# Attention and a routed FFN on one core: the zeroing of the sorted rows tied to another load, and a new order for all engines

**Trace summary.** How to read it: one execution, slowest core, us unless ns; L and a number is a source line. 1 busy time by engine, 2 the same in 40 slices (tenths; PEclk the granted TensorE clock), 3 DMA queues, 4 the chain that set the end, 5 groups by cost and what they waited for, 6 DMA issues and landing times.

```text
span 257.2 us, 6807 instructions
## 1 busy us (share of the span) xinstructions
PE 217.0 (84%) x2418; PEld 165.9 (65%) x2418; DVE 175.3 (68%) x441; ACT 149.8 (58%) x333; POOL 153.4 (60%) x224
## 2 busy tenths in 40 slices
PE   7897899999899699499930498897976979899994
PEld 5452367878687376375720487786966867677774
DVE  6898989987968978978840165552634436547885
ACT  2789974649868477247620134453633545968883
POOL 7175255807205989998989008778789986560000
PEclk9799999999999999979995589999999999999999
DMA  6980500013990010101111492465634210009652
GB/s 189 299 235 5 163 0 4 3 40 90 218 175 28 22 45 31 34 31 43 33 43 41 106 190 68 113 117 126 115 85 109 67 43 27 30 31 270 173 158 61
DMA packets 41345, 23.55 MB, mean 92 GB/s; under 512 B 12472, under 2 KB 39136, under 8 KB 41312
## 3 DMA queue, kind: packets, MB, share of 16 engines
q1 hardware_dynamic: 38704, 18.28, 30.1%
q0 software_dynamic: 2272, 4.69, 5.8%
q10 hardware_dynamic: 336, 0.14, 0.2%
HBM read 11.17 MB, written 9.38 MB: 80 GB/s over the span
## 4 chain that ended last, share of the span: by engine, by line
PE 35%; POOL 25%; issue 18%; DVE 7%; DMA 6%; ACT 5%; SPq 2%; POOLq 1%; DVEq 0%; ACTq 0%
POOL sorted_x L676 11%; POOL idle L663 7%; DMA sorted_x<-zero 4%; PE psum L1424 3%; PE psum L1422 3%; PE psum L1423 3%; PE psum L1290 2%; POOL x_sb L637 2%; DVE h_lo L1010 2%; PE psum L1291 2%; PE psum L1292 2%; PE psum L1350 2%; PE psum L1449 2%; PE psum L1450 2%; PE psum L1341 2%
## 5 line engine op out<-in xcount | busy, mean ns | idle before, releaser
L1010 DVE SCALAR_TENSOR_TENSOR h_lo<-psum,h_hi 128x512 f16<-128x512 f32 x39 | 26.5, 689 | 47.7 <-ACT h_hi L1157 29.0
L685 POOL DMA_INDIRECT sorted_y<-xn x39 | 37.8, 969 | 26.9 <-ACT xn L1165 20.2
L1157 ACT ACTIVATE h_hi<-psum 128x512 f16<-128x512 f32 x39 | 23.0, 599 | 49.9 <-PE psum L1424 45.6
L902 DVE TENSOR_TENSOR p_lo<-p_sb,p_hi 128x512 f16<-128x512 f32 (+3 forms) x56 | 38.3, 699 | 14.1 <-ACT p_sb L1042 10.9
L1036 ACT ACTIVATE p_hi<-psum 128x512 f16<-128x512 f32 (+3 forms) x56 | 30.2, 542 | 25.8 <-PE psum L1341 16.7
L676 POOL DMA_INDIRECT sorted_x<-xr,pos x32 | 33.2, 1036 | 18.7 <-issue 18.7
L1042 ACT ACTIVATE p_sb<-psum 128x512 f32<-128x512 f32 (+1 forms) x80 | 41.8, 532 | 3.5 <-PE psum L1292 2.9
L663 POOL MEMSET idle<- 1x600 f32 x71 | 41.7, 587 | 0.0
L1422 PE MATMUL psum<-v_full,w_hl 128*128 128x128 f16 x156 | 29.5, 226 | 14.2 <-DMA v_full<-sorted_x 14.0
L887 DVE TENSOR_REDUCE row_max<-psum 128x1 f32<-128x512 f32 x48 | 31.7, 684 | 3.3 <-PE psum L1267 2.0
L1267 PE MATMUL psum<-kT_hi,qT_hi 128*128 128x512 f16 (+3 forms) x80 | 25.6, 359 | 6.7 <-DVE row_max L883 3.4
(11 more groups left out here) (191 smaller groups left out, 547.7 us busy)
## 6 DMA issues: line engine op xcount, KB each, us to landing
w_raw<-in_L_ffn_w SPq DMA_DIRECT2D x16, 256.0 KB, 4.1
xn<-sorted_x SPq DMA_DIRECT2D x8, 260.0 KB, 4.4
x_sb<-in_L_attn_input_data SPq DMA_DIRECT2D x8, 256.0 KB, 5.5
xn<-sorted_y SPq DMA_DIRECT2D x8, 256.0 KB, 5.1
sorted_x<-zero SPq DMA_DIRECT2D x3, 650.0 KB, 10.3
out<-x_sb SPq DMA_DIRECT2D x6, 256.0 KB, 2.6
sorted_y<-xn POOLq DMA_INDIRECT x39
sorted_x<-zero SPq DMA_DIRECT2D x1, 585.0 KB, 11.1
```

The costliest lines, as they stand in the source:

```text
L685: pool.indirect_dma_start(out=sorted_y[:, :], out_offset=bass.IndirectOffsetOnAxis(ap=tokens, axis=0), in_=xs[:, t % SLOTS, 0:P], in_offse ...
L902: v.tensor_tensor(p_lo[:, u, off:GW], p_sb[:, u, off:GW], p_hi[:, u, off:GW], ALU.subtract).then_inc(s_plo, 1)
```

**Starting point.**

| what | value |
|---|---|
| times of three runs | 255.21, 257.63, 260.71 us |
| the profiled execution's own time | 259.0 us |
| its span | 257.2 us |
| TensorE (PE) busy | 217.0 us, 84% |
| VectorE (DVE) busy | 175.3 us, 68% |
| ScalarE (ACT) busy | 149.8 us, 58% |
| GpSimd (POOL) busy | 153.4 us, 60% |
| chain that ended last, by engine | PE 35%, POOL 25%, issue 18%, DVE 7%, DMA 6%, ACT 5% |

**Reference program.**

```python
x = L0_attn_input_data                        # (2, 2048, 128) float32
xn = _layernorm(x, axis=-1)
x = x + attn(xn, qk, ov) + ffn(xn, ...)

# attn: causal, D = 128
scores = einsum('bsd,de,bte->bst', xn, qk, xn) / SCALE      # masked below the diagonal
return einsum('bst,btd,de->bse', softmax(scores), xn, ov)

# ffn: 4096 tokens, E = 8 experts, F = 512, each token goes to one expert
eid = argmax(x @ centroids.T)
alpha = sigmoid(sum(x * centroids[eid]))
xln = layernorm(x) * ln_g[eid] + ln_b[eid]
ffn = relu(xln @ w1[eid] + b1[eid]) @ w2[eid] + b2[eid]     # written as a loop over e
out = x + alpha * ffn
```

**Patch.** SyncE walks through `ORDER` too, for the later weight loads. The zeroing (`clear_rows`) was issued at the job `W2l.4`, behind the load of the last W2; now it is issued at `W1.3`, behind the load of the last W1. `ORDER` is written anew for all engines: no job is added or dropped, and no operation changes. `MISC`, which writes the constants of the routing, on GpSimd, stands behind the first normalisation steps, and all 32 sends stand together on GpSimd, where `Vl.1`, `Vl.2`, `W2l.5` and `W2l.6` stood between them.

```diff
 ORDER = entries("""
-MISC VAR.0.1 VAR.1.2 WU LE.0.1 LE.1.2 C0 C1 C2 T.0 T.1 W1.0 W1.1 V.0 V.1 RN.0.1 RN.1.2 RN.2.3 BASE.0 BASE.1 BASE.2
...
-VAR.3.4 VAR.4.8 Ql.0 Ql.1 T.2 W1.2 W1.3 W2l.2 W2l.3 W2l.4 S.5 S.6 S.7 Vl.0 Tl.2 M.0.0.3.0 MR.0.0.3.0 M.0.0.2.0
...
-MR.0.3.3.2 X.17 V.2 CNT PL P.12 P.13 P.14 M.0.3.3.0 MR.0.3.3.0 SIG P.15 X.18 M.0.3.2.3 MR.0.3.2.3 X.19 M.0.3.2.2
...
-EH.24 EX.24 EH.25 EX.25 EH.26 EX.26 SC.0 SC.1 SC.2 SC.3 Vl.1 Vl.2 Vl.3 Sl.3 Sl.4 Vl.4 Vl.5 Vl.6 Vl.7 Ql.4 Ql.5 Sl.5
-Sl.6 Ql.6 QT.0.2.0 QT.0.2.1 SC.4 SC.5 SC.6 SC.7 SC.8 SC.9 SC.10 SC.11 W2l.5 W2l.6 SC.12 SC.13 SC.14 SC.15 SC.16 SC.17
-SC.18 SC.19 SC.20 SC.21 SC.22 SC.23 SC.24 SC.25 SC.26 SC.27 SC.28 SC.29 SC.30 SC.31 W2l.7 EH.27 EH.28 EX.27 EX.28
...
+LE.0.1 WU C0 C1 C2 VAR.0.1 VAR.1.2 BIASa LE.1.2 T.0 T.1 W1.0 W1.1 W1b.0 V.0 V.1 W1b.1 RN.0.1 RN.1.2 BASE.0 RN.2.3 MISC
...
+W1.2 W2l.0 W2l.1 W1.3 BASE.1 BASE.2 BASE.3 BASE.4 BASE.5 BASE.6 S.0 COL0 S.1 BASE.7 W2l.2 S.2 M.0.0.3.0 MR.0.0.3.0 T.2
...
+V.5 V.6 V.7 P.19 P.20 Q.4 Q.5 P.21 Q.6 X.22 M.1.0.0.0 X.23 X.24 P.22 P.23 S.3 S.4 W2l.3 W2l.4 Vl.0 Vl.1 S.5 S.6 S.7
+MR.0.3.0.1 RM.0.3 Vl.2 Sl.2 Vl.3 Vl.4 BLK Sl.3 Sl.4 Sl.5 Vl.5 Vl.6 Vl.7 Ql.4 QT.0.2.0 Ql.5 Ql.6 SC.0 SC.1 SC.2 SC.3
+SC.4 SC.5 SC.6 SC.7 SC.8 SC.9 SC.10 SC.11 SC.12 SC.13 SC.14 SC.15 SC.16 SC.17 SC.18 SC.19 SC.20 SC.21 SC.22 SC.23
+SC.24 SC.25 SC.26 SC.27 SC.28 SC.29 SC.30 SC.31 W2l.5 W2l.6 W2l.7 Qa.4 Qa.5 EX.22 Qa.6 EX.23 EH.24 EX.24 EH.25 EX.25
...
                 if job[0] == "W2l" and job[1] + RW < E:
                     load_w2(job[1] + RW)
-                if job == ("W2l", E - RW - 1):
+                if job == ("W1", E - RW1 - 1):
                     clear_rows()
```

More of the change, by code:

```diff
@@ L68 @@
 ORDER = entries("""
-MISC VAR.0.1 VAR.1.2 WU LE.0.1 LE.1.2 C0 C1 C2 T.0 T.1 W1.0 W1.1 V.0 V.1 RN.0.1 RN.1.2 RN.2.3 BASE.0 BASE.1 BASE.2
-RN.3.4 RN.4.8 W2l.0 W2l.1 COL0 BASE.3 BASE.4 BASE.5 BASE.6 BASE.7 S.0 S.1 S.2 S.3 S.4 W1b.0 W1b.1 Q.0 Q.1 C0a C1a C2a
-BIASa Ta.0 AE.0 Ta.1 AE.1 AE.2 AE.3 LE.2.3 W1h.0 W1h.1 Vf.0 Vf.1 AE.4 ROW.0.1 C1v C2v ROW.1.2 BIAS VAR.2.3 Tl.0 Tl.1
-VAR.3.4 VAR.4.8 Ql.0 Ql.1 T.2 W1.2 W1.3 W2l.2 W2l.3 W2l.4 S.5 S.6 S.7 Vl.0 Tl.2 M.0.0.3.0 MR.0.0.3.0 M.0.0.2.0
-MR.0.0.2.0 XA.2 W1l.0 Qa.0 Ta.2 W1l.1 Qa.1 M.0.0.0.0 MR.0.0.0.0 M.0.0.1.0 M.0.1.2.1 MR.0.0.1.0 RM.0.0 MR.0.1.2.1 W1b.2
@@ L84 @@
[L84 to L88, removed]
@@ L89 @@
-EH.24 EX.24 EH.25 EX.25 EH.26 EX.26 SC.0 SC.1 SC.2 SC.3 Vl.1 Vl.2 Vl.3 Sl.3 Sl.4 Vl.4 Vl.5 Vl.6 Vl.7 Ql.4 Ql.5 Sl.5
-Sl.6 Ql.6 QT.0.2.0 QT.0.2.1 SC.4 SC.5 SC.6 SC.7 SC.8 SC.9 SC.10 SC.11 W2l.5 W2l.6 SC.12 SC.13 SC.14 SC.15 SC.16 SC.17
-SC.18 SC.19 SC.20 SC.21 SC.22 SC.23 SC.24 SC.25 SC.26 SC.27 SC.28 SC.29 SC.30 SC.31 W2l.7 EH.27 EH.28 EX.27 EX.28
-EH.29 EX.29 EH.30 EH.31 EX.30 EX.31 EH.32 EX.32 EH.33 EX.33 EH.34 EX.34 EH.35 EX.35 SHa.1.0 EH.36 EX.36 EH.37 EX.37
-EH.38 EX.38 EH.39 EX.39 MR.1.0.3.0 MR.1.0.2.0 XL.24 XL.25 XL.26 M.1.0.1.0 M.1.0.0.0 M.1.1.1.1 P.26 PB.26 P.27 P.28
@@ new lines @@
+RN.3.4 RN.4.8 Q.0 Q.1 C0a C1a C2a AE.0 AE.1 Ta.0 Ta.1 AE.2 AE.3 W1h.0 LE.2.3 Vf.0 W1h.1 W1l.0 W1l.1 Vf.1 Qa.0 Qa.1
+XA.2 LE.3.4 AE.4 LE.4.8 BIAS ROW.0.1 C1v ROW.1.2 C2v Tl.0 VAR.2.3 Tl.1 VAR.3.4 VAR.4.8 Ql.0 Ql.1 M.0.0.2.0 MR.0.0.2.0
+W1.2 W2l.0 W2l.1 W1.3 BASE.1 BASE.2 BASE.3 BASE.4 BASE.5 BASE.6 S.0 COL0 S.1 BASE.7 W2l.2 S.2 M.0.0.3.0 MR.0.0.3.0 T.2
+M.0.0.1.0 MR.0.0.1.0 Tl.2 M.0.0.0.0 MR.0.0.0.0 RM.0.0 M.0.1.0.1 MR.0.1.0.1 M.0.1.3.0 MR.0.1.3.0 W1b.2 M.0.1.1.0
+MR.0.1.1.0 W1b.3 R2 M.0.1.2.0 MR.0.1.2.0 W1.4 M.0.1.1.1 MR.0.1.1.1 W1.5 Ta.2 W1h.2 W1h.3 AE.5 SH.0.0 ROW.4.8 M.0.1.2.1
@@ new lines @@
+MR.0.1.2.1 W2.0 W1l.2 W1l.3 W1l.4 W1l.5 XA.3 W2.1 M.0.1.0.0 MR.0.1.0.0 Q.2 X.0 X.1 X.2 M.0.1.3.1 MR.0.1.3.1 Ql.2
+SHa.0.0 W1h.4 R2a W1h.5 Qa.2 W2.2 EX.0 XA.5 EX.1 EX.2 W2.3 SHa.0.1 XA.7 M.0.2.0.1 RM.0.1 MR.0.2.0.1 P.0 M.0.2.3.1
+MR.0.2.3.1 M.0.2.2.1 MR.0.2.2.1 M.0.2.3.2 MR.0.2.3.2 R2n SH.0.1 P.1 M.0.2.1.1 MR.0.2.1.1 X.3 M.0.2.1.0 MR.0.2.1.0
+M.0.2.0.2 MR.0.2.0.2 X.4 X.5 M.0.2.0.0 MR.0.2.0.0 P.2 M.0.2.1.2 MR.0.2.1.2 M.0.2.2.0 MR.0.2.2.0 P.3 M.0.2.2.2
+MR.0.2.2.2 X.6 M.0.2.3.0 MR.0.2.3.0 RM.0.2 QT.0.0.0 Tl.3 Tl.4 Tl.5 QT.0.0.1 Tl.6 Tl.7 Ql.3 T.3 X.7 T.4 T.5 X.8 X.9 T.6
@@ new lines @@
+T.7 Q.3 P.4 M.0.3.2.0 MR.0.3.2.0 M.0.3.1.0 MR.0.3.1.0 P.5 M.0.3.1.1 MR.0.3.1.1 X.10 M.0.3.3.1 MR.0.3.3.1 Sl.0 CH.0
+AFF.0 AFF.1 P.6 M.0.3.3.2 MR.0.3.3.2 CH.1 P.7 SH.0.2 P.8 P.9 M.0.3.3.3 MR.0.3.3.3 M.0.3.0.3 MR.0.3.0.3 X.11 X.12
+M.0.3.0.2 MR.0.3.0.2 QT.0.1.0 QT.0.1.1 SIG P.10 P.11 V.2 CNT X.13 X.14 X.15 M.0.3.2.3 M.0.3.3.0 P.12 P.13 X.16 X.17 PL
+MR.0.3.2.3 MR.0.3.3.0 M.0.3.2.1 MR.0.3.2.1 M.0.3.1.3 MR.0.3.1.3 P.14 P.15 M.0.3.2.2 MR.0.3.2.2 M.0.3.0.0 MR.0.3.0.0
+Sl.1 P.16 M.0.3.1.2 MR.0.3.1.2 X.18 M.0.3.0.1 EX.3 EX.4 W2.4 EX.5 EX.6 Ta.3 Ta.4 Ta.5 Ta.6 Ta.7 Qa.3 Va.0 EX.7 EX.8
@@ new lines @@
+Sh.0 EX.9 EX.10 SHa.0.2 Sh.1 Sh.2 Va.1 Sh.3 EX.11 SGa EX.12 Vf.2 PICK Va.2 EX.13 EX.14 EX.15 EX.16 EX.17 Sh.4 EX.18
+Sh.5 EX.19 Sh.6 AE.6 AE.7 Va.3 Va.4 SHa.0.3 Va.5 Va.6 EX.20 EX.21 Va.7 Sh.7 X.19 X.20 X.21 V.3 V.4 P.17 SH.0.3 P.18
+V.5 V.6 V.7 P.19 P.20 Q.4 Q.5 P.21 Q.6 X.22 M.1.0.0.0 X.23 X.24 P.22 P.23 S.3 S.4 W2l.3 W2l.4 Vl.0 Vl.1 S.5 S.6 S.7
+MR.0.3.0.1 RM.0.3 Vl.2 Sl.2 Vl.3 Vl.4 BLK Sl.3 Sl.4 Sl.5 Vl.5 Vl.6 Vl.7 Ql.4 QT.0.2.0 Ql.5 Ql.6 SC.0 SC.1 SC.2 SC.3
+SC.4 SC.5 SC.6 SC.7 SC.8 SC.9 SC.10 SC.11 SC.12 SC.13 SC.14 SC.15 SC.16 SC.17 SC.18 SC.19 SC.20 SC.21 SC.22 SC.23
@@ new lines @@
+SC.24 SC.25 SC.26 SC.27 SC.28 SC.29 SC.30 SC.31 W2l.5 W2l.6 W2l.7 Qa.4 Qa.5 EX.22 Qa.6 EX.23 EH.24 EX.24 EH.25 EX.25
+EH.26 EX.26 EH.27 EX.27 EH.28 EX.28 EH.29 EX.29 W2.5 EH.30 EX.30 EH.31 EX.31 EH.32 EX.32 W2.6 EH.33 EX.33 SHa.1.0
+EH.34 EX.34 EH.35 EX.35 EH.36 EX.36 EH.37 EX.37 EH.38 EH.39 EX.38 EX.39 QT.0.2.1 X.25 X.26 X.27 XL.24 Sl.6 Sl.7 XL.25
+MR.1.0.0.0 M.1.0.3.0 MR.1.0.3.0 P.24 P.25 M.1.0.2.0 X.28 MR.1.0.2.0 M.1.0.1.0 X.29 M.1.1.2.1 MR.1.0.1.0 RM.1.0
+MR.1.1.2.1 XL.26 M.1.1.0.1 MR.1.1.0.1 PB.24 PB.25 M.1.1.0.0 MR.1.1.0.0 P.26 P.27 PB.26 M.1.1.1.1 MR.1.1.1.1 XL.27
@@ new lines @@
+XL.28 XL.29 M.1.1.3.0 MR.1.1.3.0 X.30 P.28 P.29 M.1.1.1.0 MR.1.1.1.0 PB.27 PB.28 PB.29 M.1.1.2.0 MR.1.1.2.0 X.31 X.32
+X.33 SH.1.0 XL.30 XL.31 XL.32 P.30 P.31 PB.30 M.1.1.3.1 MR.1.1.3.1 RM.1.1 XL.33 XL.34 XL.35 M.1.2.0.2 MR.1.2.0.2 PB.31
+P.32 X.34 X.35 PB.32 P.33 M.1.2.2.0 MR.1.2.2.0 X.36 P.34 PB.33 M.1.2.2.1 MR.1.2.2.1 M.1.2.1.2 PB.34 X.37 MR.1.2.1.2
+M.1.2.3.0 MR.1.2.3.0 P.35 P.36 X.38 M.1.2.3.2 PB.35 PB.36 X.39 X.40 P.37 P.38 P.39 PB.37 PB.38 PB.39 SH.1.1 W1.6 X.41
+X.42 P.40 PB.40 X.43 M.1.2.1.0 P.41 P.42 PB.41 X.44 XL.36 XL.37 XL.38 XL.39 MR.1.2.3.2 QT.0.3.0 QT.0.3.1 XL.40 XL.41
@@ new lines @@
+XL.42 XL.43 QT.1.0.0 MR.1.2.1.0 W1l.6 XL.44 QT.1.0.1 W1l.7 REG PB.42 W1.7 X.45 P.43 PB.43 M.1.2.3.1 MR.1.2.3.1 X.46
+X.47 P.44 PB.44 XL.45 XL.46 XL.47 M.1.2.0.1 MR.1.2.0.1 Ql.7 M.1.2.0.0 MR.1.2.0.0 Q.7 P.45 P.46 X.48 PB.45 PB.46
+M.1.2.2.2 MR.1.2.2.2 P.47 PB.47 X.49 X.50 X.51 XL.48 XL.49 XL.50 XL.51 QT.1.1.0 QT.1.1.1 EH.40 EX.40 W1h.6 EH.41 EH.42
+EX.41 SHa.1.1 EH.43 EX.42 EX.43 EH.44 EX.44 W1h.7 EH.45 EH.46 EX.45 EX.46 EH.47 EX.47 Qa.7 EH.48 EX.48 EH.49 EH.50
+EX.49 EX.50 EH.51 EX.51 W2.7 RE.0 RE.1 RE.2 RE.3 YS.0 RE.4 YS.1 RE.5 RE.6 RE.7 RE.8 YS.2 RE.9 RE.10 YS.3 YS.4 RE.11
@@ new lines @@
+RE.12 RE.13 RE.14 YS.5 YS.6 RE.15 RE.16 RE.17 RE.18 YS.7 YS.8 LO.0 LO.1 LO.2 M.1.2.1.1 MR.1.2.1.1 M.1.3.2.3 M.1.3.0.3
+P.48 PB.48 P.49 PB.49 P.50 PB.50 P.51 PB.51 RM.1.2 MR.1.3.0.3 MR.1.3.2.3 HI.0 HI.1 HI.2 OUT.0 OUT.1 HI.3 OUT.2 HI.4
+HI.5 LO.3 LO.4 M.1.3.2.2 MR.1.3.2.2 M.1.3.3.0 MR.1.3.3.0 OUT.3 OUT.4 LO.5 LO.6 LO.7 LO.8 LO.9 LO.10 M.1.3.0.1 HI.6
+HI.7 OUT.5 HI.8 OUT.6 HI.9 OUT.7 OUT.8 HI.10 HI.11 OUT.9 HI.12 MR.1.3.0.1 M.1.3.1.0 MR.1.3.1.0 LO.11 OUT.10 HI.13
+M.1.3.0.0 MR.1.3.0.0 M.1.3.1.3 LO.12 MR.1.3.1.3 OUT.11 HI.14 LO.13 LO.14 LO.15 LO.16 LO.17 LO.18 M.1.3.3.3 MR.1.3.3.3
@@ new lines @@
+M.1.3.2.0 MR.1.3.2.0 OUT.12 OUT.13 HI.15 OUT.14 M.1.3.3.1 HI.16 HI.17 OUT.15 HI.18 OUT.16 HI.19 OUT.17 HI.20 OUT.18
+HI.21 SH.1.2 OUT.19 HI.22 OUT.20 HI.23 OUT.21 HI.24 OUT.22 OUT.23 HI.25 OUT.24 LO.19 MR.1.3.3.1 LO.20 LO.21 LO.22
+LO.23 LO.24 LO.25 LO.26 LO.27 LO.28 LO.29 LO.30 LO.31 LO.32 LO.33 HI.26 HI.27 OUT.25 HI.28 OUT.26 HI.29 M.1.3.0.2
+MR.1.3.0.2 OUT.27 HI.30 OUT.28 HI.31 M.1.3.2.1 MR.1.3.2.1 M.1.3.3.2 MR.1.3.3.2 OUT.29 HI.32 OUT.30 HI.33 OUT.31 OUT.32
+HI.34 HI.35 OUT.33 HI.36 OUT.34 LO.34 LO.35 LO.36 LO.37 M.1.3.1.1 HI.37 M.1.3.1.2 MR.1.3.1.2 MR.1.3.1.1 RM.1.3 LO.38
@@ new lines @@
+OUT.35 HI.38 X.52 OUT.36 OUT.37 RE.19 RE.20 RE.21 RE.22 RE.23 YS.9 YS.10 RE.24 SHa.1.2 YS.11 RE.25 RE.26 RE.27 RE.28
+RE.29 YS.12 YS.13 X.53 X.54 P.52 PB.52 X.55 P.53 PB.53 X.56 X.57 P.54 SH.1.3 PB.54 P.55 OUT.38 PB.55 X.58 P.56 PB.56
+X.59 X.60 P.57 PB.57 X.61 P.58 X.62 PB.58 P.59 P.60 PB.59 PB.60 X.63 X.64 P.61 PB.61 P.62 X.65 PB.62 P.63 PB.63 X.66
+X.67 P.64 PB.64 X.68 P.65 P.66 P.67 PB.65 X.69 PB.66 X.70 PB.67 X.71 P.68 PB.68 P.69 PB.69 X.72 P.70 P.71 X.73 PB.70
+PB.71 X.74 X.75 P.72 PB.72 P.73 PB.73 X.76 X.77 P.74 P.75 PB.74 PB.75 X.78 X.79 RE.30 RE.31 RE.32 YS.14 RE.33 YS.15
@@ new lines @@
```

(8 more changed lines are left out.)

**After the run.** Faster: a run takes 6.0% less time than it did.

The kernel after takes 241.2 us (median of 10 runs, 239.06 to 244.21) and the kernel before 258.03 us (median of 10 runs, 254.36 to 262.87). The ratio is 0.9395, with a 95% interval of 0.933 to 0.9461: 6% faster; it compares only the runs of each kernel in the faster of its two states, so it is not the quotient of the medians. The forecast was 244 us with a range of 239 to 251. The two profiled executions stand further apart than the medians (237.8 against 259.0 us, spans of 236.1 and 257.2 us), so part of every difference between them is the spread between executions.

The account below looks back on a forecast made before the run. TensorE was taken to set the time nearly everywhere, except a 14.01 us hole waiting for sorted rows from GpSimd's sends, held by the zeroing. 257.6 - 13 (hole) - 1 (clock) = 243.6; predicted 244 us, 8 in 10 between 239 and 251.

Parts of the forecast that it names:

- the zeroing would land early: Start of the sends: zeroing tied to the last W1 load lands well before 68 us, removing some 11 us of waiting.
- GpSimd would have its remainders behind it by about 68.5: GpSimd before the first send: scaling, W2 and V remainders done by about 68.5 us, and the sends begin there.
- was to save 4.5 us: GpSimd send chain: two V remainders (2.19 us) and the W2 remainders leave it, first to last issue 59.96 to 55.5 us.
- at most 1 us of TensorE's hole: TensorE before the first expert product: rows ready at about 130 us, so the hole shrinks from 14 us to at most 1.
- TensorE's attention work would end at 131.07: TensorE before the expert stage: attention work finishes at 131.07 us, taken as 145.08 less 14.01.
- The 13 us forecast up to the expert stage: TensorE's hole before the first expert product: its shrinking from 14 us to at most 1 gains about 13 us.
- What follows: After the hole: stores, expert products and last attention block keep their length and all move forward together.
- The clock: TensorE after the hole: mean granted clock 0.66 over 20 us, products at 0.31 us; without it 1 us more gain.
- The way to no gain: New order delays the routing or VectorE stalls on final additions: 10 us return as new waits, time 254 us.

**Why the prediction was right, and where it was off.**

**The main cause.** The kernel before kept 32 indirect sends on GpSimd waiting until 79.4 us for a zeroing of the sorted rows that was issued at 62.5 us, and TensorE then stood still for 14.0 us before the expert stage. The forecast said that the zeroing would land early and the sends would start at about 68.5; they started at 68.64, and the first expert product at 131.4 instead of 145.1. This start had another reason than the forecast gave, which was that GpSimd would have its remainders behind it by about 68.5: GpSimd was ready at 65.1 and waited for the places of the rows, which VectorE had written at 67.6. The reverse shows that the zeroing is the cause: with the new order kept and the zeroing held back until the places of the rows were written, the first send started at 85.9, the first expert product at 146.5, and the kernel took 254.2 us instead of 241.2. That is 13.0 us, beside the 16.8 us between the kernels before and after; the expert stage then started 1.4 us later than in the kernel before.

**Which part of the change earns it.** The forecast credited the moved line. In the old order the line alone gives 247.94 us, some 10 us less than the kernel before. In the new order it gives nothing: with the line put back there, the kernel took 240.23 us and the first send waited, as in the kernel after, 3.56 us for the places of the rows. The new order ends the fifth W2 remainder, behind which the old line issues the zeroing, at about 50 us instead of 62.0, and that is early enough. Either part removes the wait; they do not add up. The forecast reached the right start of the sends without seeing this.

**The sends shrink by less than forecast.** Taking the V and W2 remainders from among the sends was to save 4.5 us (59.96 to 55.5 from first to last issue). It took 57.1 us, a saving of 2.9. A send had a mean of 1085 ns instead of 1036, which is 1.6 us over 32 of them. With the zeroing held back the mean was 1015 ns and the chain took 54.9 us. The traces show what lengthens single sends, though no run was made for it. Two rows of the kernel after:

```profile
101.65 0.69 DVE L902 TENSOR_TENSOR p_lo<-p_sb,p_hi 128x512 f16<-128x512 f32 x1
...
101.79 1.40 POOL L676 DMA_INDIRECT sorted_x<-xr,pos  x1 [0.17 <-issue]
```

A send that starts while VectorE is inside a subtraction of two tiles (`p_lo` or `xr`) lasts until 0.84 us after that subtraction ends, unless that is sooner than its usual 0.96 us: in the kernel after this holds for all 15 such sends, and of the other 16 behind the first none took over 0.98 us. So 15 sends were lengthened in the kernel after, 7 in the kernel before, and 6 with the zeroing held back, where the last part of the chain, from 128.0 us on, runs behind the attention work. The forecast took a send's length for fixed.

**The hole did not close.** The forecast left at most 1 us of TensorE's hole; 4.7 us remain. The step that failed is that TensorE's attention work would end at 131.07 as in the profile before. It ended at 126.7, and at 127.3 with the moved line alone in the old order, so it is no fixed point of either order. What moves it shows in the trace before:

```profile
102.16 3.74 DVE L902 TENSOR_TENSOR p_lo<-p_sb,p_hi 128x512 f16<-128x512 f32 x1 [0.47 <-ACT p_sb L1042]
...
103.09 2.25 POOL L727 TENSOR_TENSOR w_hl<-w_raw,w_hl 128x512 f16<-128x512 f32 x2
```

A subtraction of VectorE whose kind has a median of 0.69 us takes 3.74 us and ends 0.55 us after the two W2 remainders of GpSimd beside it. Another takes 2.22 us beside the two V remainders at 86.36 and ends 0.55 us after them. With the moved line alone the two pairs of remainders lie at 75.06 and 92.45, and there subtractions of 2.57 and 2.61 us end 0.55 us after each pair. VectorE's order is the same in these two executions. Taken instruction by instruction, the trace before is 1.3 us behind the other at 67 us, 0.8 us ahead at 77, 1.4 us behind at 89, 0.5 us ahead at 95 and 2.9 us behind at 106; each of these changes is at one of the four long subtractions. The new order has no remainders among the sends, and no such subtraction over 0.73 us. So these remainders cost VectorE time as well as the chain of sends, a cost that the forecast put at nothing; no run moved them alone. The 13 us forecast up to the expert stage were 13.7, since the rows, which set that point in the end, were ready at 131.4 where 130 was forecast.

**What follows did not keep its length.** The forecast moved the expert stage and the tail forward unchanged. The stage from the first to the last hidden product took 64.7 us instead of 70.7, and the tail 40.0 instead of 41.4. This is the order of the jobs there: with the old order put back from the expert stage on, the stage started at 131.9 and took 70.6 us, TensorE idled 9.3 us in it instead of 4.2, nearly all of the difference ahead of the products with W2, and the kernel took 245.88 us instead of 241.2. With the new order and a stage that started at 146.5, it took 65.4 us. This missed term, of 4.7 us by the medians, more than covers the 2.8 us by which the time came out under the 244 forecast, inside its range of 239 to 251. Between the two profiled executions the stage and the tail are 7.4 us of the 21.1.

**The clock.** The forecast added 1 us for a clock of 0.66 over 20 us after the hole. That stretch, 135 to 155 us, lies half inside the hole; over the 10 us behind the hole the granted clock was 0.76. In the kernel after it was 0.80 over the 10 us behind a hole of 4.7 us, and with the zeroing held back 0.82 behind one of 18.5 us, where TensorE was busy for 60.2 us in the stage against 60.5. So a gain from the shorter hole by the clock is not shown.

**The way to no gain did not come.** New waits were to give back 10 us. VectorE had the places of the rows at 67.6 us in the new order and 67.0 in the old, and its first addition of expert results, which waited 1.9 us for its load with the old order in the tail, waits for nothing in the new one.

The Trainium skill, in Perfetto Trace Analysis, section "Identifying the Most-Contended Engine", has one optimise the engine with the highest occupancy, and judges TensorE's headroom by the share of peak work done and the busy share of its weight loads instead; its section "Optimization Strategy" adds that one finds the gaps on that engine and makes what they depend on start sooner. The trace agrees: TensorE had the highest share, and the share rose from 84% to 90%, that of its weight loads from 65% to 70%, with about the same busy times; what had held it back was in the main a transfer that no engine's busy time shows.

**What to carry to other kernels.**

A transfer that prepares a buffer, such as a zeroing, should be asked for its deadline: the moment at which all else that its first user needs is ready (here 67.6 us, with 16 to 17 us from first issue to last landing, so an issue at 51.5 was as good as one at 30.4, with 0.6 us to spare in that execution). When a dependency is moved and an order is planned anew in one change, run both halves alone: here each gives the early first send, and the order gives some 7 us more (247.94 less 241.2), 4.7 of them by its part from the expert stage on. A waiting engine's best case is bounded by the next wait behind it, and both ends of that bound move between executions, so take the anchor from more than one trace if it decides the sum.

**What the runs showed of the hardware.**

- The indirect sends are not of one length: in the kernel after half take 0.96 to 0.97 us of GpSimd, six take 1.35 to 1.45 us with the same operands' shapes. A send that starts inside a VectorE subtraction of two 128x512 tiles (or smaller ones of the same kind) ends 0.84 us after that subtraction, or 0.96 us after its own start if that is later: VectorE's 101.65 to 102.34, the send's 101.79 to 103.18. Three sends, none of them in the kernel after, that began together with the subtraction kept their 0.96 us beside it. The mean moves with it (1015 ns when the sends start at 85.9, 1085 ns when they start at 68.6).
- The other way round, such a subtraction, 0.69 us as a rule, took 3.74 and 2.22 us in the kernel before and 2.61 and 2.57 us with the moved line alone. Each of the four ran beside two GpSimd operations of 1.1 us on two tiles and ended 0.55 us after them. In the traces of the new order, where no such operation stands among the sends, none took over 0.73 us.
- Holes of TensorE of 4.7, 14.0 and 18.5 us had mean granted clocks of 0.70, 0.68 and 0.64; the expert stages behind them had 0.97 each. A longer hole did not make a slower stage.
